# First attention: the lookup candidates move from GpSimd (POOL) to ScalarE (ACT)

## The chip, the cores and the metric

One Trainium2 chip, one core. The metric is the device time of one launch in microseconds. The kernel is written by hand in blocks, one instruction stream per engine, with semaphores between them. It runs four stages one after the other: first attention, first feed-forward net, second attention, last feed-forward net. The change lies in the first attention alone.

## The reference, cut to what matters

```python
# first attention, on x of 4 x 512 x 512 (32 query heads, 8 key/value heads of 64)
q, k, v = jnp.split(x @ W_qkv, (NQ * HD, (NQ + NKV) * HD), axis=-1)
q, k = _apply_rope(q, cos, sin), _apply_rope(k, cos, sin)
attn = jnp.where(mask, -jnp.inf, jnp.einsum('bqhmd,bkhd->bhmqk', q, k) * sm_scale)
w = softmax(concatenate([attn, sink]))[..., :-1]
x = _layernorm(x + (w @ v) @ W_out)
# first feed-forward net: its weights are looked up in a table of 16 numbers
w = lut[idx]                       # gate_idx, up_idx, down_idx: 0 .. 15
h = silu(x @ w_gate.T) * (x @ w_up.T)
x = _layernorm(x + h @ w_down.T)
```

The lookup `w = lut[idx]` needs nothing of the attention, so the kernel forms these weights while the first attention runs, and stores them to memory for the next stage.

## The kernel before, in words

The first attention is `first_attention`. It works in 32 units: 8 key/value head groups g (the outer loop; group 0 is written out, groups 1 to 7 are a loop on every engine) times 4 batches b. Unit u = 4g + b handles four query heads of 512 queries by 512 keys. A unit has 8 steps, two for each head (c = 0, 1: the first and the last two of the four query tiles).

In a step the engines do this, each in an order that is written out by hand:

- PE (TensorE): transposes of the probabilities of the head that is three steps back (L447), some projection or output matmuls (`early_turn`: L327, L81 to L83), the scores of this step (L426, L430, L433), more of the same (`late_turn`, with the transposes of the value block, L333, and of the reciprocals that were spread out, L340), and probabilities times values (L464). In step 3, L340 waits for `v_done`, which VectorE's `v_split` (L802, L804) gives. In step 7 it waits for the fourth `add_output` (L792).
- ACT (ScalarE): the negated row maximum of the step before (`negated_maximum`, L642 and L645, which wait for VectorE's maximum L765), in odd steps the lower half of an output (L627), two casts of transposed probabilities (`b_pT_hi`, L689), then two exponentials (L658). Behind them, in some steps, comes work for the rotary embedding of the next queries and keys: `rope_evacuate` (L613) copies a projection out of PSUM, `rope_split` (L619) rounds the rotated block to its high part. In steps 0, 1 and 5 of some units weights are cast as well (`weight_split`, L671).
- DVE (VectorE): the rests of the casts (`b_pT_lo`, L816), the maxima (L765), denominators (L772, L776), sums and normalisation (L782, L787, L792), the shuffle of the rotary embedding (L797), and its part of the lookup (below).
- POOL (GpSimd): the three elementwise operations of the rotation (`rotate`, L499, L500, L503), the rest of the rounding (`rope_rest`, L507), the spread of the reciprocals (L515), rests of outputs (L520), rests of weights (`weight_rest`, L542), and its part of the lookup (below).
- SP (SyncE): issues the DMAs that stack queries and keys, load indices and weights, and store the looked-up weights.

The lookup of one chunk of 520 indices for each of 128 partitions is done in every unit. VectorE takes the four bits of the index apart (L743 once, L746 three times). For each of the 8 pairs of neighbouring table entries a *candidate* is formed, `bit0 * step + low entry`, into one of four buffers (`four`, `odd`, `two`, `wsel`); POOL does this, L537. VectorE then merges candidates by seven predicated copies (`select`, L760). Before the change POOL forms candidates 0, 1, 2 in step 1 (0 between the rotation and its rest), 3 in step 3, 4 in step 4, 5 in step 5, 6 in step 6, 7 in step 7.

Three rows of the code set POOL's order around them: behind the candidates of step 1 comes `weight_rest` of the output weights in units with b = 1, then `spread_out` in step 2, then the rotation of the keys in step 3. In units with b = 2 `weight_rest` of 1024 elements per partition comes right behind candidate 6.

Of the kernel before, what the change touches and what calls it, by code (L numbers as in the profile page):

```python
# [5 lines left out]
ALU = mybir.AluOpType  # L6
ACT = mybir.ActivationFunctionType
# [52 lines left out]
def stand(s, engine):  # L60

    engine.sem_inc(s.stood, 1)
# [81 lines left out]
SEL = CANDS - 1  # L144
CAND_ORDER = (4, 5, 6, 7, 0, 1, 2, 3)
# [8 lines left out]
def first_attention(s, xT_hi, xT_lo):  # L154
    nc = s.nc
    with ExitStack() as ctx:
# [31 lines left out]
        lut = sb("b_lut", [P, LUT])  # L188
        lut_step = sb("b_lut_step", [P, CANDS])
        idx = sb("b_idx", [P, LC], I32)  # L190
        bit0 = sb("b_bit0", [P, 2, LC], U16)
        bit = {i: sb(f"b_bit{i}", [P, LC], U16) for i in (1, 2, 3)}
        wsel = sb("b_wsel", [P, LC])
        odd = sb("b_odd", [P, LC])
        two = sb("b_two", [P, LC])
        four = sb("b_four", [P, LC])
# [41 lines left out]
        lut_diff = sem("b_lut_diff")  # L238
        bit0_done = sem("b_bit0_done")
        bit_done = sem("b_bit_done")  # L240
        cand_done = sem("b_cand_done")
        sel_done = sem("b_sel_done")
        w_stored = sem("b_w_stored")
# [251 lines left out]
        @block.gpsimd  # L495
        def _(pool):
            def rotate(r, rows):
                pool.wait_ge(rope_sh, r + 1)
                nc.gpsimd.tensor_tensor(rope_x[rows, :], rope_x[rows, :], cos[rows, :], ALU.mult).then_inc(rope_cos, 1)  # L499
                nc.gpsimd.tensor_tensor(rope_s[rows, :], rope_s[rows, :], sin[rows, :], ALU.mult).then_inc(rope_sin, 1)  # L500
                pool.wait_ge(rope_cos, r + 1)
                pool.wait_ge(rope_sin, r + 1)
                nc.gpsimd.tensor_tensor(rope_x[rows, :], rope_x[rows, :], rope_s[rows, :], ALU.add).then_inc(rope_r, 1)  # L503

            def rope_rest(r, rows):
                pool.wait_ge(rope_hi, r + 1)
                nc.gpsimd.tensor_tensor(rope_l[rows, :], rope_x[rows, :], rope_h[rows, :].bitcast(F32),  # L507
                                        ALU.subtract).then_inc(rope_lo, 1)

            def spread_out(pair):  # L510
                pool.wait_ge(den_done, 2 * pair + 2)
                if not isinstance(pair, int) or pair > 0:
                    pool.wait_ge(rb_m, pair)
                stand(s, pool)
                nc.gpsimd.tensor_copy(spread[:], rden[:].rearrange("p h t -> p t h").unsqueeze(3)  # L515
                                      .to_broadcast([P, QT, 2, HD])).then_inc(spread_done, 1)

            def o_rest(pair, p):
                pool.wait_ge(o_hi, pair + 1)
                nc.gpsimd.tensor_tensor(o[1][:, p, :], o32[:], o[0][:, p, :].bitcast(F32),  # L520
                                        ALU.subtract).then_inc(o_lo, 1)

            def candidate(u, i):

                if i == 0:
                    pool.wait_ge(bit0_done, u + 1)
                taken = {0: 0, 3: 1, 5: 2, 6: 3, 7: 4}
                if i in taken and (not isinstance(u, int) or SEL * u + taken[i] > 0):
                    pool.wait_ge(sel_done, SEL * u + taken[i])
                if i == 4 and (not isinstance(u, int) or u > 0):  # L530
                    pool.wait_ge(w_stored, 16 * u)
                stand(s, pool)

            def put_candidate(b, i):
                j = CAND_ORDER[i]
                out = (four, odd, two, odd, wsel, odd, two, odd)[i]
                nc.gpsimd.tensor_scalar(out[:], bit0[:, b % 2, :], lut_step[:, j:j + 1], lut[:, 2 * j:2 * j + 1],  # L537
                                        ALU.mult, ALU.add).then_inc(cand_done, 1)

            def weight_rest(count, part, whi, wlo):  # L540
                pool.wait_ge(raw_hi, count)
                nc.gpsimd.tensor_tensor(wlo, part, whi.bitcast(F32), ALU.subtract).then_inc(raw_lo, 1)  # L542

            def unit(g, b, before, this):
                u = B * g + b
                full, half = slice(0, P), slice(0, HD)
                for st in range(STEPS):
                    if st == 0 and before:
                        o_rest(2 * u - 2, 0)
                    if st == 1 and this:  # L550
                        rotate(NBLOCK * u + 2, full)
                        candidate(u, 0)
                        put_candidate(b, 0)
                        rope_rest(NBLOCK * u + 2, full)
                        for i in (1, 2):
                            candidate(u, i)
                            put_candidate(b, i)
                        if b == 1:
                            weight_rest(3 * g + 2, raw_o, wo[0][:], wo[1][:])
                    if st == 2 and before:  # L560
                        spread_out(2 * u - 1)
                    if st == 2 and this and b == B - 1:
                        weight_rest(3 * g + 4, raw_w[:, :, W_REST], wq[0][:, :, W_REST], wq[1][:, :, W_REST])
                    if st == 3 and this:
                        rotate(NBLOCK * u + 3, half)
                        candidate(u, 3)
                        put_candidate(b, 3)
                        rope_rest(NBLOCK * u + 3, half)
                    if st == 4:
                        if before:  # L570
                            o_rest(2 * u - 1, 1)
                        if this:
                            candidate(u, 4)
                            put_candidate(b, 4)
                    if st == 5 and this:
                        rotate(NBLOCK * u + 4, full)
                        candidate(u, 5)
                        put_candidate(b, 5)
                        spread_out(2 * u)
                    if st == 6 and this:  # L580
                        rope_rest(NBLOCK * u + 4, full)
                        candidate(u, 6)
                        put_candidate(b, 6)
                        if b == 2:
                            weight_rest(3 * g + 3, raw_w[:, :, W_FIRST], wq[0][:, :, W_FIRST], wq[1][:, :, W_FIRST])
                    if st == 7 and this:
                        candidate(u, 7)
                        put_candidate(b, 7)

            pool.wait_ge(const_in, 16 * 5)  # L590
            weight_rest(1, raw_w, wq[0][:], wq[1][:])
            rotate(0, slice(0, HD))
            rope_rest(0, slice(0, HD))
            rotate(1, slice(0, P))
            rope_rest(1, slice(0, P))
            pool.wait_ge(lut_diff, 1)
            for b in range(B):
                unit(0, b, b > 0, True)
            with pool.Fori(1, NKV) as g:
                for b in range(B):  # L600
                    unit(g, b, True, True)
            unit(NKV, 0, True, False)

        @block.scalar
        def _(act):
# [9 lines left out]
            def rope_split(r, rows):  # L615
                act.wait_ge(rope_r, r + 1)
                if not isinstance(r, int) or r > 0:
                    act.wait_ge(stacked, 64 * r)
                nc.scalar.copy(rope_h[rows, :], rope_x[rows, :]).then_inc(rope_hi, 1)  # L619
# [45 lines left out]
            def o_split(pair, p):  # L665
                act.wait_ge(o_norm, pair + 1)
                nc.scalar.copy(o[0][:, p, :], o32[:]).then_inc(o_hi, 1)  # L667

            def weight_split(count, part, whi):
                act.wait_ge(raw_in, 16 * count)  # L670
                nc.scalar.copy(whi, part).then_inc(raw_hi, 1)  # L671

            def unit(g, b, before, this):
                u = B * g + b
                full, half = slice(0, P), slice(0, HD)
                for st in range(STEPS):
# [8 lines left out]
                    if this if st >= 3 else before:  # L685
                        j = STEPS * u + st - 3
# [20 lines left out]
                        rope_split(NBLOCK * u + 3, half)  # L707
                    if st == 6:
                        rope_split(NBLOCK * u + 4, full)
                    if st == 0 and b == 1:  # L710
                        if before:
                            act.wait_ge(out_m, QT * (u - 1))
                        weight_split(2 * g + 2, raw_o, wo[0][:])
# [12 lines left out]
            rope_split(0, slice(0, HD))  # L726
            rope_evacuate(1, 1)
            rope_split(1, slice(0, P))
            for b in range(B):
                unit(0, b, b > 0, True)  # L730
            with act.Fori(1, NKV) as g:
                for b in range(B):
                    unit(g, b, True, True)
            unit(NKV, 0, True, False)

        @block.vector
# [1282 lines left out]
```

## Time and profile before

| what | value |
|---|---|
| median of 3 runs | 2965.78 us (2965.76 to 2974.72) |
| the profiled execution: its own time | 2970.48 us |
| the profiled execution: its span | 2968.4 us |
| mean granted TensorE clock | 0.955 of full speed |
| busy: PE, DVE, ACT, POOL | 87%, 71%, 54%, 39% of the span |

The span runs from the first to the last instruction. Each engine's busy share is a mean over four stages; the stage that is changed starts its first unit at 63 us and ends near 1515 us.

### The profile page before, as it was taken

The page shows a single profiled execution, that of the slowest core. Times are in us where ns is not written, and L with a number is a line of the kernel's source. Part 1 is how long each engine was busy: PE and PEld are TensorE (multiplying, and loading weights), DVE is VectorE, ACT ScalarE, POOL GpSimd, SP SyncE. Part 2 cuts the span into 40 slices and gives each one's busy share as a digit, 9 for nine tenths or more (in the row PEclk, how much of TensorE's full clock was granted, in tenths as well). Part 3 has the DMA queues.
Part 4 walks back from the last instruction along what each step waited for, and adds up shares of the span by engine and source line. Part 5 has one row for each costly group of instructions (what it writes and reads, how often), then busy time and mean ns, then how long its engine had stood idle before and what let it go on. Part 6 is the DMA issues. An engine that isn't in the chain of part 4 may idle for free. (4 is left out here: it accounts for less than half of the span.)

```text
span 2968.4 us, 43391 instructions
## 1 busy us (share of the span) xinstructions
PE 2592.2 (87%) x12524; PEld 1963.8 (66%) x12524; DVE 2112.1 (71%) x3802; ACT 1617.6 (54%) x3761; POOL 1150.6 (39%) x993
## 2 busy tenths in 40 slices
PE   4899989989898999989945999993999999699998
PEld 3677667667666666666734777772667767588886
DVE  2888888888888888888855776765676676335534
ACT  2776666766676676666733333222676676443331
POOL 2666666666665665656610000000000000154443
PEclk9999999999999999999977999996999999799999
DMA  3212222222221212212222111112000000110000
GB/s 102 65 47 57 59 55 54 54 58 51 55 58 48 68 47 55 58 50 59 52 78 78 47 46 42 45 48 106 1 1 1 0 1 1 33 53 15 5 9 29
DMA packets 91836, 132.91 MB, mean 45 GB/s; under 512 B 11744, under 2 KB 49120, under 8 KB 90720
## 3 DMA queue, kind: packets, MB, share of 16 engines
q1 hardware_dynamic: 91616, 130.29, 15.9%
q8 instruction: 99, 1.62, 0.2%
q14 instruction: 121, 0.99, 0.1%
HBM read 59.86 MB, written 19.01 MB: 27 GB/s over the span
## 5 line engine op out<-in xcount | busy, mean ns | idle before, releaser
L816 DVE TENSOR_TENSOR b_pT_lo<-T,b_pT_hi 128x512 fp32r<-128x512 f32 x512 | 328.7, 681 | 59.6 <-ACT b_pT_hi L689 57.6
L765 DVE TENSOR_REDUCE b_mx<-S 128x2 f32<-128x1024 f32 x256 | 311.4, 1216 | 74.6 <-PE S L433 74.6
L658 ACT ACTIVATE b_probs<-S,b_nm 128x512 f32<-128x512 f32 x512 | 350.6, 699 | 0.0
L447 PE MATMUL T<-ident,b_probs 128*128 128x128 f32 x2048 | 273.1, 277 | 36.2 <-ACT b_probs L658 19.5
L447 PEld LDWEIGHTS T<-ident,b_probs 128*128 128x128 f32 x2048 | 241.2, 143 | 82.5 <-issue 46.3
L689 ACT CAST b_pT_hi<-T 128x512 fp32r<-128x512 f32 x512 | 274.4, 587 | 34.7 <-PE T L447 28.8
L464 PE MATMUL O<-b_pT_hi,b_v 128*128 128x512 f32 x512 | 222.3, 434 | 28.1 <-DVE b_pT_lo L816 28.1
L499 POOL TENSOR_TENSOR b_rope_x<-b_rope_x,b_cos 128x512 f32<-128x512 f32 (+1 forms) x98 | 159.4, 1626 | 208.6 <-DVE b_rope_s L797 208.5
L464 PE MATMUL O<-b_pT_lo,b_v 128*128 128x512 f32 x512 | 203.3, 397 | 0.0
L1507 POOL TENSOR_TENSOR e_o_lo<-e_o,e_o_hi 128x512 fp32r<-128x512 f32 x16 | 20.5, 1280 | 423.0 <-ACT e_o_hi L1570 423.0
L327 PE MATMUL M<-xT_hi,b_wq_hi 128*128 128x512 f32 x392 | 167.7, 428 | 18.0 <-POOL b_wq_lo L542 11.6
L433 PE MATMUL S<-b_kl,b_qs 128*128 128x512 f32 x512 | 182.2, 437 | 0.0
L426 PE MATMUL S<-b_kh,b_qs 128*128 128x512 f32 x512 | 164.1, 402 | 9.4 <-DMA b_qs<-b_rope_l 9.4
L520 POOL TENSOR_TENSOR b_o_lo<-b_o,b_o_hi 128x512 fp32r<-128x512 f32 x64 | 82.7, 1292 | 213.9 <-ACT b_o_hi L667 213.9
L642 ACT ACTIVATE b_over<-b_mx,b_nsink_g 128x2 f32<-128x2 f32 x256 | 75.5, 295 | 159.3 <-DVE b_mx L765 158.6
L327 PE MATMUL M<-xT_hi,b_wq_lo 128*128 128x512 f32 x392 | 159.3, 406 | 0.0
L327 PE MATMUL M<-xT_lo,b_wq_hi 128*128 128x512 f32 x392 | 158.1, 403 | 0.0
L464 PEld LDWEIGHTS O<-b_pT_hi,b_v 128*128 128x128 f32 x512 | 97.2, 190 | 88.6 <-DVE b_pT_lo L816 66.7
L507 POOL TENSOR_TENSOR b_rope_l<-b_rope_x,b_rope_h 128x512 fp32r<-128x512 f32 (+1 forms) x98 | 127.3, 1299 | 69.6 <-ACT b_rope_h L619 67.5
L1872 DVE TENSOR_TENSOR f_h<-f_silu,O 128x512 f32<-128x512 f32 x64 | 43.9, 687 | 152.4 <-PE O L1759 135.6
L956 POOL COPY x<-d_xn 128x512 f32 (+1 forms) x16 | 11.7, 758 | 351.4 <-DVE d_xn L928 351.4
L81 PE MATMUL M<-b_wo_hi,b_o_hi 128*128 128x512 f32 x256 | 113.5, 443 | 27.1 <-DVE x L792 23.4
(231 smaller groups left out, 7549.7 us busy)
## 6 DMA issues: line engine op xcount, KB each, us to landing
b_qs<-b_rope_h SPq DMA_DIRECT2D x130, 128.0 KB, 2.3
b_qs<-b_rope_l SPq DMA_DIRECT2D x130, 128.0 KB, 2.3
d_q_raw<-in_w_ternary SPq DMA_DIRECT2D x96, 128.0 KB, 2.1
b_idx<-in_idx SPq DMA_DIRECT2D x33, 260.0 KB, 2.7
b_kh<-b_rope_h SPq DMA_DIRECT2D x66, 128.0 KB, 2.3
b_kl<-b_rope_l SPq DMA_DIRECT2D x66, 128.0 KB, 2.3
w<-b_wsel SPq DMA_DIRECT2D x32, 260.0 KB, 2.1
c_raw<-w SPq DMA_DIRECT2D x13, 640.0 KB, 3.9
```

The source lines that it names most:

```text
L81: nc.tensor.matmul(out, wh, xh, start=first and i == 0, stop=False)
L327: ins = nc.tensor.matmul(s.M[:], *products[i], start=i == 0, stop=i == len(products) - 1)
L426: nc.tensor.matmul(s.S[:, bank, :], qs[:, h, P * t:P * (t + 1)], kh[:, b % 2, :], start=True, stop=False)
L433: last = nc.tensor.matmul(s.S[:, bank, :], qs[:, h, P * t:P * (t + 1)], kl[:, b % 2, :], start=False, stop=True)
L447: last = nc.tensor.transpose(s.T[:, i, P * t:P * (t + 1)], probs[:, head % 2, t, P * kt:P * (kt + 1)], s.ident[:])
L464: last = nc.tensor.matmul(s.O[:], v[:, par, 2 * c + i, :], pT[part][:, i, :], start=c + i + part == 0, stop=c + i + part == 3)
L499: nc.gpsimd.tensor_tensor(rope_x[rows, :], rope_x[rows, :], cos[rows, :], ALU.mult).then_inc(rope_cos, 1)
L507: nc.gpsimd.tensor_tensor(rope_l[rows, :], rope_x[rows, :], rope_h[rows, :].bitcast(F32), ALU.subtract).then_inc(rope_lo, 1)
L658: last = nc.scalar.activation(probs[:, h % 2, t, :], s.S[:, 2 * ((st - 1) % 2) + i, :], ACT.Exp, bias=nm[:, h % 2, t:t + 1], scale=SCALE, ...
L689: nc.scalar.copy(pT[0][:, i, :], s.T[:, i, :]).then_inc(t_hi, 1)
L765: nc.vector.reduce_max(mx[:, st % 2, :], s.S[:, 2 * (st % 2):2 * (st % 2) + 2, :], AX.X).then_inc(mx_done, 1)
L816: nc.vector.tensor_tensor(pT[1][:, i, :], s.T[:, i, :], pT[0][:, i, :].bitcast(F32), ALU.subtract).then_inc(t_lo, 1)
```

## The change

ACT forms the candidates in place of POOL: `activation` with the function Identity, the step as a per-partition scale and the lower table entry as a per-partition bias, both read from SBUF. They stand behind the exponentials, and behind `rope_evacuate` or `rope_split` of the same step; ahead of `weight_split`. Two are formed in step 1 (0 and 1), then one in each of steps 2 to 7. The waits ahead of each are the same as before, now on ACT. POOL's list loses all eight.

```diff
-            def candidate(u, i):          # POOL's, with pool.wait_ge
-            def put_candidate(b, i):
-                nc.gpsimd.tensor_scalar(out[:], bit0[:, b % 2, :], lut_step[:, j:j + 1], lut[:, 2 * j:2 * j + 1],
-                                        ALU.mult, ALU.add).then_inc(cand_done, 1)
...
                     if st == 1 and this:
                         rotate(NBLOCK * u + 2, full)
-                        candidate(u, 0)
-                        put_candidate(b, 0)
                         rope_rest(NBLOCK * u + 2, full)
-                        for i in (1, 2):
-                            candidate(u, i)
-                            put_candidate(b, i)
...
+            def candidate(u, i):          # ACT's
+                if i == 0:
+                    act.wait_ge(bit0_done, u + 1)
+                taken = {0: 0, 3: 1, 5: 2, 6: 3, 7: 4}
+                if i in taken and (not isinstance(u, int) or SEL * u + taken[i] > 0):
+                    act.wait_ge(sel_done, SEL * u + taken[i])
+                if i == 4 and (not isinstance(u, int) or u > 0):
+                    act.wait_ge(w_stored, 16 * u)
+
+            def put_candidate(b, i):
+                j = CAND_ORDER[i]
+                out = (four, odd, two, odd, wsel, odd, two, odd)[i]
+                nc.scalar.activation(out[:], bit0[:, b % 2, :], ACT.Identity, bias=lut[:, 2 * j:2 * j + 1],
+                                     scale=lut_step[:, j:j + 1]).then_inc(cand_done, 1)
...
                     if st == 6:
                         rope_split(NBLOCK * u + 4, full)
+                    for i in {1: (0, 1), 2: (2,), 3: (3,), 4: (4,), 5: (5,), 6: (6,), 7: (7,)}.get(st, ()):
+                        candidate(u, i)
+                        put_candidate(b, i)
```

The same removal is made in POOL's steps 3 to 7. Ahead of the first unit, the wait for `lut_diff` moves from POOL to ACT.

## Rows read from the trace of the kernel before

**Rows 1.** Stage's window: PE, PEld, DVE, ACT, POOL busy (count), clock, DMA share, GB/s
```profile
63.30:1504.20 1440.90, 1309.07 (x6850) 984.92 (x6850) 1233.89 (x1942) 992.12 (x2571) 916.16 (x789) 0.98 0.22 55
```
**Rows 2.** Waits from 160 to 1480 us: total us, times, longest
```profile
ACT b_over L642 <- DVE b_mx L765: 144.0, 87, 2.9
...
ACT b_rope_h L619 <- POOL b_rope_x L503: 105.4, 60, 3.2
ACT b_rope_x L613 <- PE M L327: 90.3, 58, 2.9
...
PE M L340 <- DVE b_v L804: 45.5, 30, 2.3
```
**Rows 3.** First scores of units 17, 18, 19 on PE: start, length
```profile
826.09 0.62 PE L426 MATMUL S<-b_kh,b_qs 128*128 128x512 f32 x2
...
871.03 0.63 PE L426 MATMUL S<-b_kh,b_qs 128*128 128x512 f32 x2
...
914.49 0.62 PE L426 MATMUL S<-b_kh,b_qs 128*128 128x512 f32 x2
```
**Rows 4.** ACT in unit 18 (b = 2), from step 1 into step 3
```profile
879.87 0.62 ACT L619 CAST b_rope_h<-b_rope_x 128x512 fp32r<-128x512 f32 x1 [1.90 <-POOL b_rope_x L503]
880.39 0.29 ACT L642 ACTIVATE b_over<-b_mx,b_nsink_g 128x2 f32<-128x2 f32 x1
...
880.92 1.05 ACT L689 CAST b_pT_hi<-T 128x512 fp32r<-128x512 f32 x2
882.03 0.59 ACT L613 COPY b_rope_x<-M 128x512 f32<-128x512 f32 x1
...
883.97 0.30 ACT L642 ACTIVATE b_over<-b_mx,b_nsink_g 128x2 f32<-128x2 f32 x1
```
**Rows 5.** PE and DVE in unit 18, step 3
```profile
884.10 1.09 PE L447 MATMUL T<-ident,b_probs 128*128 128x128 f32 x8 [0.50 <-ACT b_probs L658]
...
888.08 0.66 PE L340 MATMUL M<-ident,b_spread 128*128 128x128 f32 x4 [1.15 <-DVE b_v L804]
...
885.23 0.68 DVE L782 TENSOR_TENSOR b_o<-O,b_o 64x512 f32<-64x512 f32 x1
...
887.60 0.42 DVE L804 TENSOR_TENSOR b_v<-M,b_v 128x256 fp32r<-128x256 f32 x1
```
**Rows 6.** Unit 17 (b = 1): POOL's weight rest, DVE's copy beside it, PE's wait
```profile
838.57 2.36 POOL L542 TENSOR_TENSOR b_wo_lo<-b_raw,b_wo_hi 128x1024 fp32r<-128x1024 f32 x1
...
839.53 2.01 DVE L760 COPY_PREDICATED b_four<-b_bit,b_odd 128x520 f32<-128x520 uint16 x1
...
844.41 0.66 PE L340 MATMUL M<-ident,b_spread 128*128 128x128 f32 x4 [2.33 <-DVE b_v L804]
```
**Rows 7.** Unit 18 (b = 2), steps 6 and 7: POOL, DVE, PE
```profile
906.50 0.77 POOL L537 TENSOR_SCALAR b_two<-b_bit,b_lut_step,b_lut 128x520 f32<-128x520 uint16 x1
...
906.97 0.90 DVE L760 COPY_PREDICATED b_wsel<-b_bit,b_odd 128x520 f32<-128x520 uint16 x1
...
910.64 0.65 PE L340 MATMUL M<-ident,b_spread 128*128 128x128 f32 x4
```
**Rows 8.** Groups by line, whole trace: count, busy us, mean ns of one
```profile
L645 ACT ACTIVATE b_nm<-b_over,b_nsink_g 128x2 f32<-128x2 f32 x256 | 75.6, 296 | 8.3
...
L619 ACT CAST b_rope_h<-b_rope_x 128x512 fp32r<-128x512 f32 (+1 forms) x98 | 61.1, 624 | 122.7 <-POOL b_rope_x L503 122.7
...
L663 ACT ACTIVATE b_es<-b_over 128x4 f32<-128x4 f32 x128 | 27.8, 217 | 0.0
...
L537 POOL TENSOR_SCALAR b_odd<-b_bit,b_lut_step,b_lut 128x520 f32<-128x520 uint16 x128 | 99.0, 773 | 18.6 <-DVE b_wsel L760 18.6
```
**Rows 9.** Two of the b = 1 units behind the wait at L340; clock third from last
```profile
843.60:846.60 3.00, 2.19 (x16) 1.97 (x16) 2.86 (x6) 0.65 (x2) 2.85 (x3) 1.00 0.34 141
...
1204.90:1207.90 3.00, 2.25 (x8) 1.96 (x9) 2.86 (x6) 0.72 (x2) 2.80 (x4) 0.50 0.27 111
```
**Rows 10.** The same place in a unit with b = 2
```profile
887.50:890.50 3.00, 2.42 (x17) 2.20 (x18) 2.86 (x7) 1.53 (x6) 2.80 (x4) 1.00 0.02 5
```

More of the change, by code:

```diff
@@ L521, in o_rest @@
                                         ALU.subtract).then_inc(o_lo, 1)
-            def candidate(u, i):
[L525 to L532, printed above, removed]
-            def put_candidate(b, i):
-                j = CAND_ORDER[i]
-                out = (four, odd, two, odd, wsel, odd, two, odd)[i]
-                nc.gpsimd.tensor_scalar(out[:], bit0[:, b % 2, :], lut_step[:, j:j + 1], lut[:, 2 * j:2 * j + 1],
-                                        ALU.mult, ALU.add).then_inc(cand_done, 1)
             def weight_rest(count, part, whi, wlo):
@@ L565, in unit @@
                         rotate(NBLOCK * u + 3, half)
-                        candidate(u, 3)
-                        put_candidate(b, 3)
                         rope_rest(NBLOCK * u + 3, half)
@@ L571, in unit @@
                             o_rest(2 * u - 1, 1)
-                        if this:
-                            candidate(u, 4)
-                            put_candidate(b, 4)
                     if st == 5 and this:
                         rotate(NBLOCK * u + 4, full)
-                        candidate(u, 5)
-                        put_candidate(b, 5)
                         spread_out(2 * u)
@@ L581, in unit @@
                         rope_rest(NBLOCK * u + 4, full)
-                        candidate(u, 6)
-                        put_candidate(b, 6)
                         if b == 2:
                             weight_rest(3 * g + 3, raw_w[:, :, W_FIRST], wq[0][:, :, W_FIRST], wq[1][:, :, W_FIRST])
-                    if st == 7 and this:
-                        candidate(u, 7)
-                        put_candidate(b, 7)
             pool.wait_ge(const_in, 16 * 5)
@@ L595, in _ @@
             rope_rest(1, slice(0, P))
-            pool.wait_ge(lut_diff, 1)
             for b in range(B):
@@ L728, in _ @@
             rope_split(1, slice(0, P))
+            act.wait_ge(lut_diff, 1)
             for b in range(B):
```

## The prediction

> **What bounds the kernel now.** I read four views in this order: busy time by stretch, the list of waits, then the timeline of single units, engine by engine, and last the granted clock in short windows.
>
> The changed stage is the first attention. From the first scores to the end of the 32nd unit's own work PE is busy 1309 of 1441 us, 91%; DVE 86%, ACT 69%, POOL 64% [rows 1]. By these shares ACT has 449 us to spare and POOL 525 us, so a move of work between them looks free. The list of waits says where ACT's spare time lies, and that is what decides. ACT waits for the row maximum 87 times in 29 units, three times a unit, 1.66 us each; for PE's projections 58 times, twice a unit, 1.56 us each; and for POOL's rotation twice a unit, 1.76 us each [rows 2]. These waits have fixed places. The three for the maximum are those ahead of steps 6, 7 and 8 (step 0 of the next unit). Ahead of steps 2, 3, 4 and 5 ACT reaches its maximum late and doesn't wait: in unit 18 the L642 of step 2 (880.39) follows L619 at once, and that of step 3 (883.97) follows the exponentials at once [rows 4].
>
> PE's own idle time is small, and its largest piece is the wait of L340 in step 3 for the value block, 45.5 us in 30 waits [rows 2]: 1.15 us in unit 18 [rows 5], 2.33 us in unit 17 [rows 6]. So the unit's period is PE's work plus a few waits, and the largest is the end of this chain, all of it back to back: POOL's rotation ends; ACT L619 (879.87), L642, L645, two casts L689 (880.92), copy L613 (882.03), two exponentials; PE's transposes (884.10); ACT meanwhile L642 (883.97), L645, L627, L689; DVE L782 (885.23), two L816, L802, L804 (887.60, ends 888.02); PE L340 (888.08) [rows 4, 5]. The question is how much ACT work the change puts into this chain.
>
> **The price of one candidate on ACT.** No row shows this form. A cast of 512 elements, SBUF to SBUF, takes 624 ns (L619). An operand read as a per-partition pointer shows in L645 against L663: 296 against 217 ns, 79 ns. Two pointers, scale and bias, make 624 + 2 x 79 = 782 ns, and 8 more elements some 7: 0.79 us, an estimate from these rows [rows 8]. The next instruction starts before the last one ends: L619 takes 0.62 us and its successor starts 0.52 us after it [rows 4]. So a candidate takes 0.69 us of ACT's order. Bounds: 0.52 if pointers cost nothing, 0.79 if nothing overlaps. POOL's 773 ns each go [rows 8].
>
> The Trainium skill, page "ScalarE: Activation LUTs", section "What ACT_TABLE_LOAD costs", gives 186 ns plus 0.833 ns an element plus 93 ns a pointer operand, less an overlap of 93 ns between neighbours; that would be an estimate of 0.71 us for 520 elements, and the sum below would grow by about 2 us (32 units, three candidates in the chain, 0.02 us each).
>
> **Step by step through a unit.** Candidates 0 and 1 stand behind L619 in step 1 and ahead of L642 at 880.39. The pause that ACT has before L619 (1.90 us, for POOL) lies ahead of them and hides nothing. They push L642, and with it both casts, by 1.38 us. The casts end at 881.97, the next could start at 881.87, and L613 starts at 882.03, so 0.16 us is absorbed there [rows 4]. PE's transposes come 1.2 us later. Candidate 2 stands behind the exponentials of step 2, just ahead of the L642 at 883.97, where again no pause exists: 3 x 0.69 - 0.16 = 1.9 us of delay for L642, L627, L689, and so for L782, L804 and L340. DVE and PE have no work of their own that could fill this, since L782 at 885.23 and L340 waited for the chain already. **L340 moves by 1.9 us.**
>
> Candidate 3, in step 3, has L619 of the keys ahead of it, which waits for POOL, whose rotation waits for DVE's shuffle; that shuffle moves by the 1.4 us of step 2, not by 1.9. With the candidate, ACT is then about 2.1 us late, 0.2 more than PE. What waits for ACT next are DVE's rests, which move by 1.9 us on their own, and PE's transposes of the next head, which come two steps later. Nothing more. Candidate 4 comes behind L613 in step 4, again without a pause before L642; but DVE, which takes ACT's casts there, is itself held by shuffle, copy and bit extraction. I take nothing, and put 0.69 x 32 = 22 us on the upper side for it. Candidates 5, 6 and 7 fall into the three waits of 1.66 us for the maximum [rows 2] and are hidden; without that cover they would cost 0.69 us each. The waits of the candidates themselves are met: DVE makes the copy that each needs at least half a step before ACT arrives. Queued behind them on ACT would be the next maximum. DVE's copies find their candidates in time, the last of them (7, step 7) by some 2 us. No DMA moves; SP's store of the finished chunk waits for DVE alone.
>
> **What POOL gives back.** Units with b = 1. There POOL forms candidates 1 and 2, then the weight rest L542 for 2.36 us (from 838.57), and the rotation of the keys starts late; DVE's predicated copy, started at 839.53 beside L542, takes 2.01 us and ends 0.61 us after L542 [rows 6], where such a copy takes 0.9 us with less in its way [rows 7]. Unit 17 lasts 44.94 us, unit 18 43.46 [rows 3]: 1.48 us are the price of this pile. Without candidates 1 and 2 L542 starts 1.5 us earlier, and DVE's copy comes 1.2 to 1.4 us later than before, so both are clear of each other and the rotation is on time. I count the whole 1.48 us as gained: 1.90 - 1.48 = **+0.4 us** for b = 1.
>
> Units with b = 2 get the opposite. Candidate 6 (`two`) runs on POOL 906.50 to 907.27, and DVE's copy into `wsel`, begun at 906.97, gets through ahead of the next L542 [rows 7]. With the candidate gone L542 begins at 906.50, 0.47 us ahead of the copy, and the copy ends, as in unit 17, 0.61 us after it: 906.50 + 2.36 + 0.61 = 909.47 in place of 907.87, 1.6 us. Behind it on DVE stand L782, two L816 and the fourth L792, for which L340 of step 7 (910.64) waits with nearly no slack: about 1.5 us of new wait on PE. So b = 2: 1.9 + 1.5 = **+3.4 us**. What could save it is DVE arriving first; ACT's weight cast in step 5, now behind candidate 5, would have to be 0.5 us late. I give that one chance in four.
>
> Units with b = 0 and b = 3: **+1.9 us** each (in b = 3 a short weight cast stands in the same chain and changes nothing of it).
>
> Eight units of each: 8 x (1.9 + 0.4 + 3.4 + 1.9) = **61 us**. With 0.52 us a candidate the first delay is 1.4 us, and without the 1.5 us in b = 2 it is 8 x (4 x 1.4 - 1.48) = 33 us; with 0.79, 8 x (4 x 2.2 - 1.48 + 1.5) = 71 us.
>
> **The clock.** The granted clock fell to its lower level (1.2 of 2.4 GHz) behind PE's wait at L340 in 4 of the 8 units with b = 1, as at 1204.90, where 8 matmuls were begun in 3 us; in the others, as at 843.60, it stayed at the upper one and 16 were begun [rows 9]. After the shorter waits of the other classes it stayed up, as in unit 18 [rows 10]. In the new kernel PE idles about 0.50 + 1.2 = 1.7 us ahead of the transposes and 1.15 + 0.7 = 1.8 us ahead of L340, in every unit: between the 1.15 that never did it and the 2.33 that did it half the time, but twice in a row. I take half of the units, 16, which is 12 more than now. A fall takes up to 1.5 us of PE's work (half of 3 us); as waits behind it absorb some, I take 1.1: **13 us**. Bounds: none more, and 28 more at 1.5 us, 42 us.
>
> Sum: 61 + 13 = **74 us**. The profiled execution took 2970.48 us, its span 2968.4, and the median of the runs is 2965.78. On the median: 2965.8 + 74 = **3040 us**.
>
> **Rivals.** (a) *The delay is partly swallowed*: the candidate takes 0.52 us, the copy in b = 2 slips through, the clock holds. 33 us, so 2999. For it: both prices are estimates. Against: pointers cost 79 ns each elsewhere. 17%. (b) *The clock falls in nearly every unit*: 61 + 42, so 3069. For it: two waits close together. 16%. (c) *All eight candidates are exposed*: 8 x 0.69 x 32 = 177 us, 3143. Against it stand three waits of 1.66 us a unit. 2%. (d) *Faster*: the pile on POOL in b = 1 is the thing that costs, and ACT's additions hide. Then 8 x 1.48 = 12 us are gained: 2954. It decides if ACT could form candidates 0 to 2 while it waits for POOL; they would need to stand ahead of L619, and they stand behind. 4%. By the page "SBUF — State Buffer" of the Trainium skill (section "SBUF: two separate sides"), a GpSimd instruction and a VectorE one that needs the shared port exclude each other for a whole instruction; by that rule fewer POOL instructions free DVE everywhere. The trace agrees with the exclusion (2.01 us for the copy beside L542, [rows 6]), which cuts both ways here. (e) *Nothing measurable*: gain and loss cancel, 2966. 3%.
>
> My forecast, 3010 to 3060: 58%. Between 0.3% bounds (about 9 us, what a measurement of this kernel tells from no change): faster 4%, same 3%, slower 93%. The range runs from 3000, next to (a), to 3070, (b).
>
> **What the profile will show.** L537 is gone from POOL; ACT has 256 activations of 0.79 us on 128 x 520. The wait of L340 for L804 grows from 45.5 us to about 1.8 us a unit, and that of L447 for L658 appears in each unit with 1.7 us. In b = 1, L760 into `b_four` falls from 2.0 us to under 1 us; in b = 2, L760 into `b_wsel` grows to 2.5 us. ACT's wait for the maximum falls below 100 us in the same stretch. I am wrong if ACT finds pauses ahead of L642 in steps 2 and 3, or if DVE's relief shortens the chain between L627 and L804.

## The result, and the profile after

The changed kernel takes 3027.47 us (median of 4 runs, 3024.31 to 3045.6), the kernel before on the same chip 2970.25 us. The ratio is 1.020, 95% interval 1.015 to 1.025: slower by about 57 to 60 us. The forecast was 3040 us, plus 74; the sign, the place and most of the terms held, and the amount was 14 to 17 us too high.

First the stage as a whole, as in [rows 1]: from the first scores to the end of the 32nd unit's own work in the changed kernel.

```profile
60.90:1565.30 1504.40, 1325.09 (x6840) 999.24 (x6841) 1207.28 (x1938) 1167.44 (x2823) 711.94 (x533) 0.97 0.20 53
```

The columns are those of [rows 1]. ACT is busy 1167 us in place of 992, POOL 712 in place of 916, and PE's share fell from 91% to 88%. The list of waits, from 160 to 1500 us, is the one to hold against [rows 2]:

```profile
PE O L464 <- DVE b_pT_lo L801: 59.4, 57, 1.9
PEld M L340 <- DVE b_v L789: 56.7, 29, 2.3
...
ACT b_rope_h L584 <- POOL b_rope_x L503: 74.4, 58, 2.2
ACT b_over L607 <- DVE b_mx L750: 71.5, 56, 2.3
...
PE M L340 <- DVE b_v L789: 44.4, 26, 1.9
...
PE M L340 <- DVE x L777: 11.1, 7, 1.6
...
PE T L447 <- ACT b_probs L623: 8.5, 25, 0.4
```

ACT's wait for the maximum halved, since candidates fill it (144.0 to 71.5 us). Two waits of PE are new in size: L464 for `b_pT_lo`, and, 7 times 1.6 us, L340 for the fourth L777 (L792 before). The first of them in the kernel before, from 160 to 1480 us:

```profile
PE O L464 <- DVE b_pT_lo L816: 19.9, 37, 0.6
```

Now a unit with b = 2, unit 22, on ACT; its first scores start at 1100.24. It answers to [rows 4].

```profile
1109.04 0.62 ACT L584 CAST b_rope_h<-b_rope_x 128x512 fp32r<-128x512 f32 x1 [1.89 <-POOL b_rope_x L503]
1109.57 0.82 ACT L647 ACTIVATE b_four<-b_bit,b_lut,b_lut_step 128x520 f32<-128x520 uint16 x1
1110.30 0.81 ACT L647 ACTIVATE b_odd<-b_bit,b_lut,b_lut_step 128x520 f32<-128x520 uint16 x1
1111.01 0.28 ACT L607 ACTIVATE b_over<-b_mx,b_nsink_g 128x2 f32<-128x2 f32 x1
...
1114.37 0.84 ACT L647 ACTIVATE b_two<-b_bit,b_lut,b_lut_step 128x520 f32<-128x520 uint16 x1
1115.09 0.31 ACT L607 ACTIVATE b_over<-b_mx,b_nsink_g 128x2 f32<-128x2 f32 x1
```

The pause of 1.89 us for POOL stands ahead of L584 as before, and the two candidates behind it. No bracket stands at either L607: ACT didn't wait there, so the candidates are delay. A candidate takes 0.82 us and its successor starts 0.72 us after it. PE and DVE in the same unit, against [rows 5]:

```profile
1112.86 0.50 PE L464 MATMUL O<-b_pT_hi,b_v 128*128 128x512 f32 x1 [1.36 <-DVE b_pT_lo L801]
...
1114.54 1.09 PE L447 MATMUL T<-ident,b_probs 128*128 128x128 f32 x8 [0.35 <-ACT b_probs L623]
...
1119.21 0.66 PE L340 MATMUL M<-ident,b_spread 128*128 128x128 f32 x4 [1.83 <-DVE b_v L789]
```

```profile
1138.11 2.52 DVE L745 COPY_PREDICATED b_wsel<-b_bit,b_odd 128x520 f32<-128x520 uint16 x1
...
1142.59 0.68 DVE L777 TENSOR_TENSOR x<-x,M 128x512 f32<-128x512 f32 x1
```

```profile
1136.38 1.29 POOL L507 TENSOR_TENSOR b_rope_l<-b_rope_x,b_rope_h 128x512 fp32r<-128x512 f32 x1 [2.05 <-ACT b_rope_h L584]
1137.62 2.40 POOL L525 TENSOR_TENSOR b_wq_lo<-b_raw,b_wq_hi 128x1024 fp32r<-128x1024 f32 x1
```

L340 comes 18.97 us after the unit's first scores; before it was 17.05 (888.08 - 871.03, [rows 3, 5]). That is 1.92 us. The last two fences are step 7 of the unit, against [rows 7]: with candidate 6 gone POOL's weight rest starts at 1137.62, 0.49 us ahead of DVE's copy, and the copy takes 2.52 us in place of 0.90 and ends 0.61 us after POOL's instruction. PE then waits 1.6 us for L777.

The granted clock, in four windows of the changed kernel (columns as in [rows 9]):

```profile
1072.30:1075.30 3.00, 2.99 (x10) 2.51 (x11) 2.63 (x5) 1.82 (x4) 1.65 (x2) 0.50 0.00 0
1119.30:1122.30 3.00, 3.00 (x20) 2.66 (x21) 2.79 (x6) 2.58 (x6) 1.56 (x2) 1.00 0.00 0
311.10:314.10 3.00, 2.98 (x10) 2.49 (x11) 2.64 (x5) 1.82 (x4) 1.65 (x2) 0.50 0.02 5
928.90:931.90 3.00, 3.00 (x13) 2.53 (x11) 1.90 (x5) 2.13 (x5) 1.28 (x1) 0.50 0.06 16
```

The first and third are units with b = 1 (21 and 5), the second and fourth with b = 2 (22 and 18), all behind the same wait of 1.83 us at L340. The clock stayed up in unit 22 and fell in unit 18. Unit 18 took 48.46 us, unit 22 46.83: this fall cost 1.6 us.

The length of a unit is the distance between the first scores of two units. The table has the medians over 31 units by class, and how often the granted clock dropped to its lower level (a "fall") from the first scores of the first unit to those of the last, by class and in all. In two experiments, the one with eight more operations and the one with one more in step 2, DVE's first maximum of the unit marks its start instead:

| kernel | b = 0 | b = 1 | b = 2 | b = 3 | falls | us at the lower level |
|---|---|---|---|---|---|---|
| before | 43.87 | 45.40 | 43.53 | 48.45 | 1+4+0+6 = 11 | 41 |
| changed | 45.36 | 46.93 | 46.82 | 48.59 | 3+7+2+9 = 21 | 85 |

Summed, not by medians, the stage grew by 64.1 us from the first scores of the first unit to those of the last: 15.0 for b = 0, 8.8 for b = 1, 29.0 for b = 2 (8 units each), 11.1 for b = 3 (7 units). The rest of the program was 5.5 us shorter: 2.4 ahead of the first scores and 3.1 behind the last unit's first scores, although the last unit's own work, which the change delays as in the others, became 1.4 us longer (41.98 to 43.34 us to the end of its last maximum). From the last product of the stage (L464) to the end all ten kernels of this document run the same code, and it took 1446 to 1461 us in their profiled executions (1454.8 before, 1450.3 changed). So what lies outside the stage differs by more than 5.5 us from one execution to the next, and the stage's own length is the surer measure.

### The profile page after: what moved, and what is told of

It reads as the page before. It is cut to its first block and busy times, and to the rows that moved or that the text cites. A ratio compares the mean times of both kernels' runs of the same rounds, so it can differ in the third digit from the quotient of the medians.

```text
span 3027.0 us, 43116 instructions
## 1 busy us (share of the span) xinstructions
PE 2605.8 (86%) x12524; PEld 1976.9 (65%) x12524; DVE 2087.8 (69%) x3802; ACT 1794.6 (59%) x4017; POOL 946.6 (31%) x737
## 5 line engine op out<-in xcount | busy, mean ns | idle before, releaser
L447 PE MATMUL T<-ident,b_probs 128*128 128x128 f32 x2048 | 281.7, 283 | 29.2 <-issue 16.0
L447 PEld LDWEIGHTS T<-ident,b_probs 128*128 128x128 f32 x2048 | 249.2, 146 | 78.2 <-issue 42.3
L464 PE MATMUL O<-b_pT_hi,b_v 128*128 128x512 f32 x512 | 226.9, 443 | 71.5 <-DVE b_pT_lo L801 71.5
L499 POOL TENSOR_TENSOR b_rope_x<-b_rope_x,b_cos 128x512 f32<-128x512 f32 (+1 forms) x98 | 161.5, 1648 | 309.1 <-DVE b_rope_s L782 309.1
L464 PE MATMUL O<-b_pT_lo,b_v 128*128 128x512 f32 x512 | 208.2, 407 | 0.0
L464 PEld LDWEIGHTS O<-b_pT_hi,b_v 128*128 128x128 f32 x512 | 99.5, 194 | 133.7 <-DVE b_pT_lo L801 110.6
L500 POOL TENSOR_TENSOR b_rope_s<-b_rope_s,b_sin 128x512 f32<-128x512 f32 (+1 forms) x98 | 131.7, 1344 | 0.0
L503 POOL TENSOR_TENSOR b_rope_x<-b_rope_x,b_rope_s 128x512 f32<-128x512 f32 (+1 forms) x98 | 125.8, 1284 | 14.4 <-POOL b_rope_s L500 0.5
```

The costliest lines, as they stand in the source:

```text
L447: last = nc.tensor.transpose(s.T[:, i, P * t:P * (t + 1)], probs[:, head % 2, t, P * kt:P * (kt + 1)], s.ident[:])
L464: last = nc.tensor.matmul(s.O[:], v[:, par, 2 * c + i, :], pT[part][:, i, :], start=c + i + part == 0, stop=c + i + part == 3)
```

## The experiments

All ratios are to the kernel before on the same chip, with their 95% interval. The theories: P, what counts is where in ACT's order a candidate stands; L, what counts is how much ACT has to do; C, the loss is mostly the lower clock level.

### Candidates 0 and 1 into ACT's wait for POOL

```diff
                     if not this:
                         continue
+                    for i in {1: (0, 1)}.get(st, ()):
+                        candidate(u, i)
+                        put_candidate(b, i)
...
-                    for i in {1: (0, 1), 2: (2,), 3: (3,), ...
+                    for i in {2: (2,), 3: (3,), ...
```

> The changed kernel with candidates 0 and 1 of step 1 moved ahead of rope_split, into ACT's wait of 1.9 us for POOL's rotation; all else as changed. Theory P (position): only candidates that stand ahead of the next row maximum in steps 1 to 3 cost anything. The two casts come 1.4 us earlier, PE's new wait of about 1.4 us for b_pT_lo in step 2 goes, and each unit is 1.2 to 1.4 us shorter than in the changed kernel: 38 to 43 us less, and up to 10 us more if the clock falls less often, so 2975 to 2990 us. Rival L (load): ACT's added work costs by its amount; the eight candidates are still there, so 3020 to 3035. Rival C (clock): the loss is mostly the lower clock level; then the time follows the count of falls.

Measured: 2978.38 us, ratio 1.0029 (1.0013 to 1.0044); of the 57 us 49 are gone with two lines of order. Units: 44.04, 44.37, 45.46, 47.29 us; 12 falls, 48 us at the lower level. ACT in unit 22 of this kernel, whose first scores start at 1070.71:

```profile
1077.51 0.83 ACT L647 ACTIVATE b_four<-b_bit,b_lut,b_lut_step 128x520 f32<-128x520 uint16 x1
1078.22 0.83 ACT L647 ACTIVATE b_odd<-b_bit,b_lut,b_lut_step 128x520 f32<-128x520 uint16 x1
1079.51 0.62 ACT L584 CAST b_rope_h<-b_rope_x 128x512 fp32r<-128x512 f32 x1 [0.47 <-POOL b_rope_x L503]
1080.04 0.29 ACT L607 ACTIVATE b_over<-b_mx,b_nsink_g 128x2 f32<-128x2 f32 x1
```

The wait for POOL shrank from 1.89 to 0.47 us, so 1.4 us of candidates fit into it, and PE's wait for `b_pT_lo` in step 2 went. L340 still waits 1.83 us, for candidate 2. The wait is no shorter, but L340 comes earlier: 17.61 us into the unit, against 18.97 in the changed kernel. P is right within its range, L is out.

### POOL's weight rest waits for DVE's copy

```diff
                         if b == 2:
+                            pool.wait_ge(sel_done, SEL * u + 4)
                             weight_rest(3 * g + 3, raw_w[:, :, W_FIRST], ...
```

> The changed kernel with one wait more: in units with b = 2 POOL's weight rest of 1024 elements waits until DVE has made its fourth predicated copy. Theory P: the copy falls from 2.5 us to about 0.75 us, PE's wait of 1.6 us at the transposes of step 7 goes, units with b = 2 are 1.5 us shorter: 8 x 1.5 = 12 us, so about 3015 us; the other units don't move. Rival L: no change, 3027. Rival C: less than 5 us unless falls go with it.

Measured: 3019.35 us, ratio 1.0156 (1.0139 to 1.0173). The copy is back at its length:

```profile
L746 DVE COPY_PREDICATED b_wsel<-b_bit,b_odd 128x520 f32<-128x520 uint16 x32 | 24.0, 751 | 0.0
```

In the changed kernel the same group, over all classes, was

```profile
L745 DVE COPY_PREDICATED b_wsel<-b_bit,b_odd 128x520 f32<-128x520 uint16 x32 | 38.1, 1191 | 0.0
```

so 32 x 0.44 = 14 us of DVE's time. Units with b = 2 were together 8.6 us shorter (377.9 to 369.3), not 12: the clock fell in four of them instead of two, at 1.6 us each. Units without a fall went from 46.82 to 45.35 us. The place is shown, and the clock took a part of the gain.

### All candidates in ACT's pauses, without and with that wait

```diff
+                    for i in {1: (0, 1), 3: (2,), 4: (3,), 5: (4, 5)}.get(st, ()):   # ahead of rope_*
...
+                    for i in {7: (6, 7)}.get(st, ()):                                # behind
```

> The same eight candidates on ACT, placed in its pauses: 0 and 1 ahead of rope_split in step 1, 2 ahead of rope_split in step 3, 3 ahead of rope_evacuate in step 4, 4 and 5 behind the exponentials of step 5, 6 and 7 behind those of step 7. Theory P: units with b = 0 and 3 as in the kernel before (43.9 and 48.4 us), b = 1 1.5 us shorter than before for POOL's shorter queue, b = 2 1.5 us longer for the held copy: 2960 to 2972 us. Rival L: 3020 to 3035, since ACT does as much work as in the changed kernel. Rival C: by the falls.

> Both: candidates in ACT's pauses, and in units with b = 2 the weight rest waits for DVE's fourth copy. Theory P: b = 1 gains 1.5 us a unit against the kernel before, the others are as before, and the clock falls in the b = 1 units (4 of 8, about 1.1 us each) go: 12 + 4 = 16 us less than before, 2945 to 2957 us. Rival L: 3015 to 3030.

Measured: 2962.71 us, ratio 0.9963 (0.9949 to 0.9978), without the wait; 2942.51 us, ratio 0.9895 (0.9867 to 0.9924), with it. The first lies in P's range, the second 2.5 us below it. ACT forms the same eight candidates; 128 of them are this group of the kernel with the wait (831 ns in the other as well):

```profile
L648 ACT ACTIVATE b_odd<-b_bit,b_lut,b_lut_step 128x520 f32<-128x520 uint16 x128 | 106.3, 831 | 0.0
```

In units with b = 0 to 3 the medians with the wait are 43.39, 44.05, 43.40 and 46.42 us. Without the wait, the work of every engine is that of the changed kernel and the time is 65 us less by order alone; with it, 85 us. L is out for good. This is the version that beats both. The stage is 27.5 us shorter than before: 12.8 in b = 1, 11.8 in b = 3. In b = 1 a unit without a fall took 44.9 us before and takes 44.05 here, so 0.9 us are place, not the 1.5 of the expectation, and the rest is four falls fewer. In b = 3 it is mostly the clock, which the expectation had left out: behind the end of a round of the loop it had fallen 6 times before and fell not once here. The kernel before has no such unit without a fall to compare. In the kernel without candidates (below) the one such unit without a fall took 46.57 us, the others 47.25 to 48.55; here all six took 46.3 to 46.7. Two windows, of the kernel before and of this one:

```profile
959.10:962.10 3.00, 2.99 (x11) 2.77 (x12) 1.06 (x2) 1.57 (x3) 0.00 (x0) 0.50 0.03 8
```

```profile
944.60:947.60 3.00, 3.00 (x19) 2.47 (x19) 1.29 (x2) 2.46 (x6) 0.80 (x1) 1.00 0.03 8
```

### POOL's part alone: no candidates at all

```diff
-                nc.gpsimd.tensor_scalar(out[:], bit0[:, b % 2, :], ...).then_inc(cand_done, 1)
+                pass     # buffers zeroed once, VectorE's copies stay
```

> The kernel before with the candidates left out on POOL and formed nowhere (the four buffers are zeroed once, DVE merges them as before; the looked-up weights are zero, all later stages do the same work). It shows what POOL gives back, alone. Theory P: units with b = 1 1.5 us shorter (45.4 to 44.0), units with b = 2 1.5 us longer (43.5 to 44.9) for the copy held by the weight rest, the rest unchanged: 0 us net, less up to 8 us for clock falls in b = 1, so 2960 to 2972. Rival L (relief everywhere, POOL's share of work matters by its amount): DVE runs free of POOL, 2930 or less.

Measured: 2954.11 us, ratio 0.995 (0.993 to 0.997). Units: 43.43, 43.71, 44.86, 47.84 us; 7 falls. b = 1 gains 1.7 us and b = 2 loses 1.3, as P has it. It is 6 us below my range, with b = 0 shorter by 0.4 us a unit, which I had not seen, and 7 falls in place of 11. The relief that L expects everywhere isn't there: DVE's three bit extractions (L746 before) took 1081 ns on average and still take 1064 with no candidate on any engine, so it isn't the candidates that make them long. One of 1.52 us, from 621.85, stands beside the rotation's L499 (621.41 to 623.07):

```profile
L737 DVE TENSOR_SCALAR b_bit<-b_idx 128x520 uint16<-128x520 uint16 x96 | 102.2, 1064 | 0.0
```

Beside it the kernel with all candidates in ACT's pauses and no wait: 43.49, 44.06, 44.85, 47.70 us. Eight candidates a unit on ACT, well placed, cost at most 0.4 us, in b = 1.

### ACT's part alone: eight more operations

```diff
+                    for i in {1: (0, 1), 2: (2,), 3: (3,), 4: (4,), 5: (5,), 6: (6,), 7: (7,)}.get(st, ()):
+                        put_extra(u, b, i)      # candidate's form, 432 columns, bfloat16, into an unread tile
```

> The kernel before, POOL's candidates kept, plus eight more operations on ACT at the places where the changed kernel has its candidates: the same form, 432 columns in place of 520, into a tile that nobody reads. It shows ACT's part alone. Each takes some 0.65 us of ACT's order. Theory P: L340 of step 3 comes 1.7 to 1.9 us later in units with b = 0, 2, 3 and 0.5 to 0.7 in b = 1, where POOL's pile had held it: 8 x 5.9 = 47 us and 5 to 15 for the clock, so 3018 to 3032; no held copy in b = 2. Rival L: 8 x 0.65 x 32 = 166 us at full exposure.

Measured: 3016.63 us, ratio 1.0172 (1.0153 to 1.0190). Units: 45.28, 46.90, 45.30, 50.11; 15 falls. That is 1.4 us below the range of P. L340 comes 18.9 us into the unit in b = 0, 1 and 2 alike: 1.8 to 1.9 us later than before (17.1, 17.0) in b = 0 and 2, and 0.7 later (18.2) in b = 1, as P has it. In b = 2 a unit is 1.8 us longer than before, with no held copy (0.90 us): the difference to the changed kernel's 46.82 is POOL's 1.5 us. In b = 1 the clock fell in 6 of 8 units.

### One more operation, in step 2 or in step 7

```diff
                         put_candidate(b, i)
+                        if i == 2:              # the other kernel: i == 7
+                            put_extra(u, b, i)
```

> The changed kernel with one more such operation (432 columns) behind candidate 2 in step 2, ahead of the row maximum for which ACT has no pause. Theory P: it goes straight into the chain, 0.65 to 0.75 us a unit, 20 to 24 us: 3045 to 3055. Rival L: the same 20 to 24. (The pair with the next run tells them apart.)

> The changed kernel with the same added operation behind candidate 7 in step 7, in front of a pause of 1 to 2.3 us. Theory P: hidden, 0 to 3 us: 3024 to 3033. Rival L: 20 to 24 us, 3047 to 3052, as in step 2.

Measured: 3076.44 us, ratio 1.0358 (1.0338 to 1.0379), in step 2; 3039.64 us, ratio 1.0244 (1.0227 to 1.0261), in step 7. Both lie outside what I had written for P (3045 to 3055, 3024 to 3033), 49 and 12 us above the changed kernel (46 and 12 by the ratios, as the kernel before was 3 us faster beside these two). The waits say that the place did what P says. The wait of L340 (L342 here), from 160 us on, in step 2's kernel and then in step 7's:

```profile
PE M L342 <- DVE b_v L802: 70.1, 29, 2.5
```

```profile
PE M L342 <- DVE b_v L802: 43.8, 27, 1.9
```

The operation in step 2 (758 ns) made the single wait 0.63 us longer, 1.83 to 2.46; in step 7 it left it at 1.83. What I missed is the clock. Behind the wait of 2.46 us it fell in nearly every unit, 32 falls and 120 us at the lower level. In step 7's kernel, with waits as in the changed one, it fell 26 times against 21: 7 of 8 units with b = 2 against 2 of 8. Two windows, a unit with b = 0 in the first kernel and one with b = 2 in the second:

```profile
1048.80:1051.80 3.00, 3.00 (x13) 2.56 (x11) 2.23 (x5) 1.54 (x4) 1.04 (x1) 0.50 0.25 57
```

```profile
1121.60:1124.60 3.00, 3.00 (x13) 2.51 (x12) 2.04 (x5) 1.90 (x5) 1.27 (x1) 0.50 0.03 5
```

Five more falls at 1.6 us in b = 2 are 8 of the 12 us, and the one unit of that class without a fall took 46.79 us, as in the changed kernel. In step 2's kernel 11 more falls are 18 us and the place is 20, together 38 of the 49, and the rest stays open; the medians (47.58, 47.62, 49.07, 50.07) agree in b = 0, 2.2 us above the changed kernel, 0.63 by place and 1.6 by a fall. So C is true as a second cause: the clock adds to what the place does. It isn't the first cause: units with b = 2 in which it didn't fall, before or after the change, have the full 3.3 us, and those with b = 0 have 1.5.

By the stage alone (first scores of the first unit to those of the last), which the varying rest of the program doesn't touch, the ten kernels are:

| kernel | stage, us |
|---|---|
| before | 1397.4 |
| changed | 1461.5 |
| 0 and 1 into ACT's wait | 1415.1 |
| weight rest waits | 1451.8 |
| all in pauses | 1388.4 |
| all in pauses, weight rest waits | 1369.9 |
| no candidates | 1387.1 |
| eight more operations on ACT | 1442.3 |
| one more in step 2 | 1506.2 |
| one more in step 7 | 1469.7 |

The order alone is 73 us here, and the operation in step 7 costs 8 us, which is what the five more falls of b = 2 cost.

## Why the prediction was right or wrong, point by point

- **The price of a candidate.** 0.79 us long and 0.69 us of ACT's order were expected, 0.82 and 0.72 measured. The estimate of 0.71 us that was worked out from the Trainium skill's page "ScalarE: Activation LUTs", section "What ACT_TABLE_LOAD costs", was nearer to the 0.72 of this trace.
- **The chain to L340.** 1.9 us later was the forecast, 1.92 is measured in unit 22, and the first experiment takes 1.4 of it back. Right. But the first of the two waits on the way was put down to the wrong pair: I expected 1.7 us at L447 for the exponentials, and it is 1.36 us at L464 for DVE's `b_pT_lo` and 0.35 us at L447. The casts, pushed by the same two candidates, come due first. The sum is the same 1.7 us.
- **b = 0.** 1.9 us were expected, 1.5 came. The delay up to L340 is the full 1.9 us, so the step that failed is to put it down as the unit's delay: from L340 to the next unit's first scores unit 20 takes 26.38 us in place of 26.78. Behind L340 DVE's small sum for the denominators (L772) had stood beside POOL's candidate 3, had taken 0.55 us and more in six units of this class, and had ended with it, as in unit 16 of the kernel before:

```profile
800.06 0.77 POOL L537 TENSOR_SCALAR b_odd<-b_bit,b_lut_step,b_lut 128x520 f32<-128x520 uint16 x1
800.29 0.55 DVE L772 TENSOR_TENSOR b_den<-b_rs,b_es 128x4 f32<-128x4 f32 x1
```

  In unit 8, where it began 0.07 us earlier, it took 0.15 us, and the unit 43.42 us. Now the sum (L757) takes 0.15 us in unit 20, and the normalisation and PE's next projection gain 0.4 us. Without any candidates the stretch is 26.37 us, and 26.38 with eight more operations on ACT and POOL's candidates kept: the two had met by their timing, and moving either of them parts them. It isn't the load on POOL.
- **b = 1.** POOL's pile dissolved as forecast: DVE's copy into `b_four` takes 0.72 us in place of 2.01 and L340 comes 18.99 us into unit 21, as late as in b = 2 and no later. By medians the class lost 1.5 us and not 0.4; the difference is the clock, which fell in 7 of the 8. Without a fall such a unit took 44.9 us before; the changed kernel has only the first one of the class without (45.14), the kernel with one more operation in step 7 has a later one, 45.39, so the place costs about 0.5 us.
- **b = 2.** 3.4 us forecast, 3.3 measured, with the held copy at 2.52 us (forecast 2.5). The chance of one in four that it slips through didn't come.
- **b = 3.** 1.9 us forecast, 11.1 / 7 = 1.6 measured, but made of other parts: the delay is there, while the falls of the clock moved, 9 of them against 6, three at the end of a round of the loop where there had been six. Five of the others lie ahead of L340 and cost next to nothing up to there: in unit 27 the wait of L340 is 0.73 us in place of 1.83, and L340 comes at 19.51 us as in unit 19, which has none there.
- **The clock.** 12 more falls forecast and 10 measured. The cost of one was taken as 1.1 us. Around L340 it is 1.6 in b = 2 of the changed kernel, and 1.0 in b = 1 of the kernel before (45.93 in unit 5 against 44.9). The assumption that they spread over all classes was wrong: b = 1 had them nearly always, b = 0 and 2 rarely. Its net cost can only be estimated, since some falls lie where PE waits anyway: 8 x (1.5 + 0.5 + 3.3) + 7 x 1.8 = 55 us by place, from the units without a fall and, in b = 3, from L340, which leaves some 9 of the 64 to the clock, where 13 were forecast.
- **Candidates 3 to 7.** Hidden, as forecast. From L340 to the next unit, where candidates 3 to 7 stand, unit 20 takes 26.38 us with them on ACT and 26.37 with none formed at all. ACT's wait for the maximum is 71.5 us (below 100 was expected), and an added operation in step 7 left the wait of L340 at 1.83.
- **The sum.** For 31 units the forecast is 59 us by place and 13 by the clock, 72; 64.1 were measured in the stage. Too large were b = 0 (1.5 us a unit against 1.9) and the clock's part. Then 5.5 us came back outside the stage, within what that part of the program varies by. In the stage the forecast is 8 us too high.

The rival "faster" named the right remedy, though the change itself wasn't it: candidates ahead of L619 do hide, and with POOL's weight rest held back the kernel gains 1%.

## What to carry to other kernels

An engine's spare time is not a sum but a list of places: work put in front of the pause cost at most 0.4 us a unit here, the same work behind it cost in full, and the order within one engine's list decided 65 us here at the same load. When work leaves an engine, look at what starts earlier in its place and whom that holds. And count how often PE's clock falls as a result by itself, since equal waits brought different numbers of falls.

## What the runs showed of the hardware that was not expected

- A predicated copy on DVE (0.75 us) that starts 0.5 us behind a POOL instruction of 2.4 us takes 2.52 us: it ends 0.61 us after POOL's end, in [rows 6] and in the changed kernel alike.
- The granted clock fell behind the same wait of 1.83 us at L340 in 7 of 8 units of one class and in 2 of 8 of another; behind the pause at the end of a loop round it fell 6 times of 6 in the kernel before (2.7 to 3.0 us) and never in the best kernel (2.35 to 2.7 us), but once behind 2.40 us in the kernel without candidates. The length of the wait alone doesn't tell.
- A fall around the wait at L340 cost 1.6 us a unit in b = 2 of the changed kernel and 1.0 in b = 1 of the kernel before. Why the same wait brings falls in one class of units and not in another was not tried.
